# A recurrent stage: the decay as exact bf16 parts, box moves by DMA, and one gate product a step

## The edit

- **Decay.** The decay comes in as one column per chunk, [128, 8]. POOL makes -relu of it and splits it into three bf16 parts that add up to it (six small instructions). PE transposes the [128, 24] parts into PSUM once, ACT copies them to `decay_t` [24, 128]. The moving operand `t_rem16` [24, 512] holds the remaining steps, with zeros in all rows but those of its chunk, so one product of 24 rows in bf16 adds the decay of one chunk. The load of the decay row and POOL's work on it (L1329) go.
- **Box moves.** ACT takes the Ln of `box_xy` in one instruction of 128 partitions. Eight DMAs on SP's queue do the moves; SP waits for `box_wh`, then for the Ln. The context and later weights are loaded after them. DVE waits for the DMAs in place of ACT's copies.
- **Order at the start.** PE does `r_v(0)` between `r_k(0)` and `r_k(1)`. After `r_k(3)` in step 0 it waits for the first sine and cosine and issues three products whose result nobody reads.
- **Gates.** One gate product a step in steps 1 to 8 (GATES = 8), after `r_decay` and `r_k`; `box_relu` once a step on each engine; `log_g` from step 6; `r_out` from step 9, with ten buffers `y_sb`.
- **ACT's order.** `r_e(n+2)` now stands before `r_er1(n)`.

```diff
+LOG_STEPS = 6 ; GATES = 8 ; Y_BUFFERS = 10
...
 SP, after the rkvo loads:
+            def box_moved(k, t):
+                for h in range(2):
+                    for bh in range(2):
+                        r = 32 * (2 * bh + h)
+                        sp.dma_start(box_half(angle, h)[64 * bh + 32 * k:64 * bh + 32 * k + 32], t[r:r + 32])\
+                            .then_inc(s.box_in[h], 16)
+            sp.wait_ge(s.box_wh, 1)
+            box_moved(1, box_wh)
+            sp.wait_ge(s.box_mv, 1)
+            box_moved(0, box_xy)
...
 PE:
-                mm(half(pA, h), decay_row[:, ch * P:(ch + 1) * P], rows(c("t_rem")[0:1], 8), start=False,
+                mm(half(pA, h), decay_t[:], rows(t_rem16[:, ch * S:(ch + 1) * S], 8), start=False,
...
+            nc.tensor.transpose(pD[0:3 * NCH, 0:64].bitcast(BF16), decay_16[:], ident16[:])
             r_k(0)
+            r_v(0)
             r_k(1)
-            r_v(0)
             r_v(1)
...
                 r_r(n)
                 if n + 2 < RWKV_STEPS:
                     r_v(n + 2)
-                if 1 <= n <= BOX_STEPS:
-                    box_product(2 * n - 2)
                 if n >= 1 and n + 2 < RWKV_STEPS:
                     r_decay(n + 2)
                 if n + 3 < RWKV_STEPS:
                     r_k(n + 3)
-                if 1 <= n <= BOX_STEPS:
-                    box_product(2 * n - 1)
-                if n > BOX_STEPS:
+                if n == 0:
+                    pe.wait_ge(s.box_sin, 2)
+                    pe.wait_ge(s.decay_t, 1)
+                    for _ in range(3):
+                        mm(half(pD, 0), mean_w, half(x, 0))
+                if 1 <= n <= GATES:
+                    box_product(n - 1)
+                if n > GATES:
...
 ACT:
+            act.wait_ge(s.decay_p, 1)
+            nc.scalar.activation(decay_t[:], pD[0:3 * NCH, 0:64].bitcast(BF16), ACT.Copy)
...
             mix(0)
-            box_moved(0, box_xy, ACT.Ln)
+            nc.scalar.activation(box_xy, box_xy, ACT.Ln).then_inc(s.box_mv, 1)
             mix(1)
-            box_moved(1, box_wh, ACT.Copy)
...
                 r_inverse(n - 1)
-                if 2 <= n <= BOX_STEPS + 1:
-                    box_relu(2 * n - 3)
                 if n + 2 < RWKV_STEPS:
                     r_eu(n + 2)
                 r_er(n)
-                r_er1(n)
-                if n <= BOX_STEPS:
-                    box_relu(2 * n - 2)
                 if n + 2 < RWKV_STEPS:
                     r_e(n + 2)
+                r_er1(n)
+                if n <= GATES:
+                    box_relu(n - 1)
                 if LOG_STEPS <= n < LOG_STEPS + 8:
                     log_g(n - LOG_STEPS)
...
 DVE:
-                if 3 <= n <= BOX_STEPS + 2:
-                    box_relu(2 * n - 5)
+                if 3 <= n <= GATES + 2:
+                    box_relu(n - 3)
...
-                if 2 <= n <= BOX_STEPS + 1:
-                    box_relu(2 * n - 4)
```

More of the change, by code:

```diff
@@ L35 @@
 WEIGHTS_BY = (0, 1, 2, 2, 2, 3, 3, 3)
-BOX_STEPS = 4
-LOG_STEPS = 5
+GATES = 8
+LOG_STEPS = 6
+Y_BUFFERS = 10
 PI_IN = 0.03141592
-CONST_COLS = dict(ident=128, mean=128, t_rem=64, head_mask=4, q_delta=16)
+CONST_COLS = dict(ident=128, mean=128, t_rem=64, head_mask=4, q_delta=16, chunk=8)
 PAR_COLS = dict(br=8, bk=8, bv=8, u=8, bo=1, xbq=8, xbk=8, xbv=8, xbo=1, bg=2, wg=32, abq=1, abk=1, abv=16,
-                box_n=32)
+                box_n=32, decay=8)
 def offsets(cols):
@@ L60, with build_program @@
     pass
-def build_program(nc, xT, ctxT, boxes, rkvo, decay, par_in, const_in, xw_in, ffn_in, l1_in, out, g_scratch):
+def build_program(nc, xT, ctxT, boxes, rkvo, par_in, const_in, xw_in, ffn_in, l1_in, out, g_scratch):
     with ExitStack() as ctx:
@@ L137, in build_program @@
         pairs = [t.rearrange("p (a c) -> p a c", a=2) for t in terms]
-        y_sb = [cb(HALF) for _ in range(6)]
-        decay_row = cb(NCH * P)[0:1]
+        y_sb = [cb(HALF) for _ in range(Y_BUFFERS)]
+        decay = sb("decay", [P, NCH])
+        decay_16 = sb("decay_16", [P, 3 * NCH], BF16)
+        decay_t = sb("decay_t", [3 * NCH, P], BF16)
+        t_rem16 = sb("t_rem16", [3 * NCH, NCH * S], BF16)
         ca = carver(arena_a)
@@ L209, in build_program @@
         s.w_in = [sem(f"w_in{j}") for j in range(4)]
-        s.decay_in = sem("decay_in")
+        s.decay_set = sem("decay_set")
+        s.decay_p = sem("decay_p")
+        s.decay_t = sem("decay_t")
+        s.box_in = [sem("box_in0"), sem("box_in1")]
         s.w_psum = sem("w_psum")
@@ L575, in r_out @@
                 if n < 2:
-                    pe.wait_ge(s.g_relu_dve, 2 * BOX_STEPS)
-                    pe.wait_ge(s.g_relu_act, 2 * BOX_STEPS)
+                    pe.wait_ge(s.g_relu_dve, GATES)
+                    pe.wait_ge(s.g_relu_act, GATES)
                 pe.wait_ge(s.y_done, n + 1)
-                mm(half(pD, h), w_o[ch], y_sb[n % 6], start=n < 2, stop=False, skip_group_check=True)\
+                mm(half(pD, h), w_o[ch], y_sb[n % Y_BUFFERS], start=n < 2, stop=False, skip_group_check=True)\
                     .then_inc(s.o_acc, 1)
+            pe.wait_ge(s.decay_set, 7)
+            pe.wait_ge(s.box_n, 1)
+            nc.tensor.transpose(pD[0:3 * NCH, 0:64].bitcast(BF16), decay_16[:], ident16[:]).then_inc(s.decay_p, 1)
             r_k(0)
+            r_v(0)
             r_k(1)
-            r_v(0)
             r_v(1)
@@ L1005, in _ @@
                 nc.scalar.activation(t, t, ACT.Ln).then_inc(s.box_ln, 1)
+            act.wait_ge(s.decay_p, 1)
+            nc.scalar.activation(decay_t[:], pD[0:3 * NCH, 0:64].bitcast(BF16), ACT.Copy).then_inc(s.decay_t, 1)
             act.wait_ge(s.box_q, 1)
@@ L1014, in mix @@
                         .then_inc(s.mix_next, 1)
-            def box_moved(k, t, function):
-                for h in range(2):
-                    for bh in range(2):
-                        r = 32 * (2 * bh + h)
-                        nc.scalar.activation(box_half(angle, h)[64 * bh + 32 * k:64 * bh + 32 * k + 32], t[r:r + 32],
-                                             function).then_inc(s.box_mv, 1)
             mix(0)
             act.wait_ge(s.box_xy, 1)
-            box_moved(0, box_xy, ACT.Ln)
+            nc.scalar.activation(box_xy, box_xy, ACT.Ln).then_inc(s.box_mv, 1)
             mix(1)
-            act.wait_ge(s.box_wh, 1)
-            box_moved(1, box_wh, ACT.Copy)
             def box_sines():
@@ L1322, in _ @@
             pool.wait_ge(s.const_in, 16)
+            g.tensor_tensor(t_rem16.rearrange("p (c t) -> p c t", c=NCH), cols(c("chunk")[0:3 * NCH], S),
+                            rows(c("t_rem")[0:3 * NCH], NCH), ALU.mult).then_inc(s.decay_set, 1)
             pool.wait_ge(s.par_in, 16)
+            g.tensor_scalar(decay[:], p("decay"), 0.0, -1.0, ALU.max, ALU.mult).then_inc(s.decay_set, 1)
+            for i in range(3):
+                part = decay_16[:, NCH * i:NCH * i + NCH]
+                pool.wait_ge(s.decay_set, 2 + 2 * i)
+                g.tensor_copy(part, decay[:]).then_inc(s.decay_set, 1)
+                if i < 2:
+                    pool.wait_ge(s.decay_set, 3 + 2 * i)
+                    g.tensor_tensor(decay[:], decay[:], part, ALU.subtract).then_inc(s.decay_set, 1)
             for i, w in enumerate((wg_sin, wg_cos)):
@@ L1941, in constants @@
         q_delta=q[:, None] % 16 == np.arange(16)[None],
+        chunk=q[:, None] % NCH == np.arange(NCH)[None],
     )
@@ L1972 @@
         box_n=boxes.reshape(4, 4, 4, 16, 2, 2).transpose(0, 5, 3, 4, 1, 2).reshape(P, 32),
+        decay=chunked(a["L0_attn_time_decay"]),
     )
@@ L1988 @@
     arrays = dict(xT=x_t, ctxT=ctx_t, boxes=boxes.reshape(4, 256, 2, 2).transpose(0, 3, 2, 1).reshape(8, HALF), rkvo=rkvo,
-                  decay=a["L0_attn_time_decay"][None, :], par=par, const=constants(), xw=xw, ffn=ffn,
+                  par=par, const=constants(), xw=xw, ffn=ffn,
                   l1=l1)
```

17 lines of the change are left out of this document (7 added, 10 removed).

## The program it belongs to

```python
def _L0_attn_ref(x, ...):                      # 16 heads of 64 = 1024 channels
    R, K, V = (time_interp(x, eps) @ W.T + b for each of r, k, v)
    w = relu(time_decay)
    W = -w * (t - arange(1, t + 1))            # decay: channel times steps that remain
    e  = exp(clip(W + K, -20, 10))
    eu = exp(clip(U + K, -20, 10))
    A = shift(cumsum(e * V)) + eu * V
    B = shift(cumsum(e)) + eu
    return (sigmoid(R) * A / B) @ Wo.T + bo

def _L0_xattn_ref(queries, keys, values, boxes, ...):
    emb = box_relational_embedding(boxes)      # sin and cos of logs of box differences and sizes
    g = relu(einsum('bnmd,hd->bhnm', emb, Wg) + bg)
    mn = softmax(log(clip(g, 1e-6)) + q k / 8)
    return (mn @ v) @ Wo.T + bo

x = x + _L0_attn_ref(_layernorm(x), ...)
x = x + _L0_xattn_ref(_layernorm(x), ctx, ctx, boxes, ...)
```

## Where the time went without the edit

| | |
|---|---|
| median of 3 runs | 379.1 us (374.66 to 380.24) |
| the profiled execution | 379.22 us, its span 377.3 us |
| mean granted TensorE clock | 0.913 of full speed |
| PE, DVE, ACT, POOL busy | 86%, 75%, 60%, 22% of the span |
| the recurrent stage | from the first key product at 18.39 us to the residual L1529 at 131.35 us |

### Its profile

How to read it: one execution, slowest core, us unless ns; L and a number is a source line. 1 busy time by engine, 2 the same in 40 slices (tenths; PEclk the granted TensorE clock), 3 DMA queues, 4 the chain that set the end, 5 groups by cost and what they waited for, 6 DMA issues and landing times.

```text
span 377.3 us, 8282 instructions
## 1 busy us (share of the span) xinstructions
PE 323.6 (86%) x3415; PEld 187.0 (50%) x3415; DVE 283.3 (75%) x425; ACT 225.1 (60%) x369; POOL 84.8 (22%) x75
## 2 busy tenths in 40 slices
PE   5179799999999699999999899966678999999992
PEld 1023233333323257778777775322224676776881
DVE  2869767888899847987987845688833778998456
ACT  2984976588898642645455555578733446555321
POOL 3200343456566300000730000000002333321000
PEclk9756799999999899999999999995698999999757
DMA  5940000006898880000000000000000021200001
GB/s 163 392 174 0 1 1 2 0 0 72 94 187 112 103 327 2 3 2 2 3 2 2 2 3 2 1 0 0 0 0 0 10 39 30 39 10 3 2 2 56
DMA packets 31110, 17.35 MB, mean 46 GB/s; under 512 B 26337, under 2 KB 28641, under 8 KB 30434
## 3 DMA queue, kind: packets, MB, share of 16 engines
q1 hardware_dynamic: 31074, 16.84, 19.4%
HBM read 11.59 MB, written 5.24 MB: 45 GB/s over the span
## 4 chain that ended last, share of the span: by engine, by line
PE 57%; DVE 19%; ACT 16%; issue 6%; DMA 1%; DVEq 0%; SPq 0%; ACTq 0%
PE psum L456 51%; PE psum L837 3%; PE psum L644 2%; ACT arena_b L1242 2%; DVE arena_b L1511 1%; ACT psum L1074 1%; ACT arena_b L1078 1%; ACT arena_b L1058 1%; ACT psum L1069 1%; DVE arena_a L1598 1%; ACT logg L1021 1%; ACT arena_b L1064 1%; DVE arena_a L1583 1%; DVE small L1588 1%; DVE arena_a L1590 1%
## 5 line engine op out<-in xcount | busy, mean ns | idle before, releaser
L1336 POOL TENSOR_TENSOR arena_a<-arena_a,arena_b 128x1024 f32<-128x1024 f32 x15 | 31.8, 2121 | 62.0 <-DVE arena_b L1485 62.0
L456 PE MATMUL psum<-arena_b 64*64 64x9 f32 (+2 forms) x804 | 38.8, 286 | 2.7 <-ACT arena_b L1215 1.6
L1497 DVE TENSOR_TENSOR_SCAN arena_a<-arena_b,psum 128x512 f32<-128x512 f32 x32 | 37.4, 1206 | 0.4
L456 PE MATMUL psum<-xc,logg 128*128 128x512 f32 x32 | 20.2, 718 | 10.2 <-DVE sq L1471 10.2
L456 PEld LDWEIGHTS psum<-arena_b 64*64 64x64 f32 (+2 forms) x804 | 19.5, 137 | 18.1 <-issue 16.2
L1781 DVE TENSOR_REDUCE small<-psum 128x16 f32<-128x1024 f32 x16 | 19.6, 1224 | 11.8 <-PE psum L456 11.3
L1242 ACT ACTIVATE arena_b<-psum 128x512 f32<-128x512 f32 x32 | 17.6, 595 | 16.4 <-PE psum L837 16.4
L456 PE MATMUL psum<-arena_a 64*64 64x64 f32 (+1 forms) x576 | 25.4, 266 | 0.5 <-DVE arena_a L1618 0.5
L456 PE MATMUL psum<-xn,logg 128*128 128x512 f32 x32 | 19.8, 705 | 5.4 <-DVE arena_b L1511 5.4
L456 PEld LDWEIGHTS psum<-arena_a 64*64 64x64 f32 (+1 forms) x576 | 13.9, 141 | 16.6 <-issue 12.9
L1492 DVE SCALAR_TENSOR_TENSOR arena_b<-psum,par,arena_b 128x1024 f32<-128x1024 f32 x16 | 20.4, 1276 | 0.2
(11 more groups left out here) (232 smaller groups left out, 717.6 us busy)
## 6 DMA issues: line engine op xcount, KB each, us to landing
g_scratch<-arena_a SPq DMA_DIRECT2D x64, 64.0 KB, 2.6
logg<-g_scratch SPq DMA_DIRECT2D x4, 1024.0 KB, 5.5
logg<-in_rkvo SPq DMA_DIRECT2D x8, 256.0 KB, 4.4
xw<-in_xw SPq DMA_DIRECT2D x1, 2048.0 KB, 10.3
ffn_w<-in_ffn SPq DMA_DIRECT2D x1, 576.0 KB, 11.2
x<-in_xT SPq DMA_DIRECT2D x2, 256.0 KB, 3.1
arena_a<-in_ctxT SPq DMA_DIRECT2D x1, 512.0 KB, 5.9
l1w<-in_l SPq DMA_DIRECT2D x1, 512.0 KB, 11.9
```

The costliest lines, as they stand in the source:

```text
L456: return nc.tensor.matmul(o, l, r, start=start, stop=stop, **kw)
L1336: g.tensor_tensor(two, two, pairs[n % 3][:, :, HALF + 1:], ALU.add).then_inc(s.ab_done, 1)
L1497: return v_.tensor_tensor_scan(sums[n % 3][:, i * HALF:(i + 1) * HALF], pairs[n % 3][:, i, 0:HALF], scan_mask, 0.0, ALU.add, ALU.mult)
```

## Measured

Faster: a run takes 3.5% less time than it did.

The changed kernel took 365.19 us (median of four, 364.24 to 365.80) beside 379.3 for the kernel before: a ratio of 0.965 (0.957 to 0.973). Forecast were 373.6, so the gain of 14 us was more than twice the 5.6 that the sum gave, and the time lies under the range. In later executions the kernel before took 373.6 to 375.4 in 46 of 55 and some 5 us more in the other nine; of the first four three took the 5 more. Beside the later ones the changed kernel took 363.47 (361.37 to 364.47), a ratio of 0.970 (0.966 to 0.974).

What follows compares the result with a forecast made beforehand. Limits were ACT's queue at the start, PE in four gate steps, ACT and DVE in the rest. Start gain 6.0 less 0.4 in gate steps, nothing elsewhere, took 379.2 to 373.6 us; range 366.5 to 380.5.

Steps and rivals of the forecast that it cites:

- the sum: Whole kernel: 6.0 gained up to the second divisor less 0.4 in the gate steps, 5.6 us in all.
- The base of the sum: The profiled execution of the kernel before, 379.22 us, taken to lie at the median of the runs shown, 379.1.
- The late steps: Steps behind the gate steps: left at 5.21 us each, no gain, with -1.5 to +1 over four steps.
- The start: Start to second divisor: ACT's queue limits; `d(1)` at 45.3 against 51.28, a gain of 6.0 us.
- The moves: Box DMAs at the start: 0.46 us each to issue, 2.4 to transfer, landing at 21.0, costing nothing.
- the cover of 2.4 us: Start: slack hiding the box transfer, used up if a DMA takes 4.8 us; beyond that each microsecond counts whole.
- The gate steps: Eight steps with a gate product: 5.97 us each, 7.11 with a log; 51.2 against 50.8 before, no gain.
- the loop: Gate steps: ACT-PE circle of exponential, decay, `r_k`, gate product, relu and next inverse, 5.97 us, longer than PE's work.
- The decay product's pitch: Gate steps: the bf16 decay product estimated at 0.33 us, against 1.12 for the f32 product.
- The first one: Rival: DVE's own work sets gate steps at about 5.3 us and the logs hide; 365 us, chance 0.12.
- The falling clock: Rival: PE's clock falls in gate steps, some 3 us a step, making the kernel slower; 388 us, chance 0.09.
- The other two rivals: Start gives 2 to 4 us less, 377, chance 0.11; decay product not cheaper, 381, chance 0.06.

Runs made afterwards that it cites:

- a_decay_f32: The changed kernel with the transposed decay and its masked moving operand kept in float32 instead of bf16: 377.44 us, ratio to before 1.010.
- a_half_first: a_relu_late with the box DMAs sorted by half, both parts of half 0 first: 353.47 us, ratio to before 0.946.
- a_warm_start: a_half_first with eight more unread products in PE's waits of the start: 354.22 us.
- a_relu_late: The changed kernel with ACT's gate relu moved behind the next step's reciprocal and first exponential: 355.90 us, ratio to before 0.952.
- a_no_unread: The changed kernel without the three unread products behind the fourth key product and without their waits: 365.18 us.
- a_er1_first: The changed kernel with ACT's addition of one put back before the second exponential of the step two ahead: 368.22 us; a later run of it, 368.37.
- a_four_old: The changed kernel with two gate products in each of steps 1 to 4 and ACT's order of before in those steps: 359.41 us.
- a_half_tail: a_half_first with one unread product of 256 columns in PE's wait ahead of the last attention tiles: 355.81 us.

## Afterwards

### Why the prediction was wrong, point by point

**The base of the sum: the step that failed most.** The sum was made against one profiled execution of 379.22 and took everything behind the stage along as a constant. That execution had 13.7 us at half clock near its end; four of the 18 traces have that (tails of 28.6 to 28.8), the other 14 take 23.6 to 23.8. In most executions before is a kernel of 374.2. Against that base the same sum gives 368.6, and the changed kernel, at 363.5 to 365.2, gained 9 to 11 us, not 14: the rest of the miss, 3.4 to 5.1, lies in the stage. Of its 55 later executions 46 ran without the 5 us: they come from the executions that happened to stand for it, and are not shown to be the change's. Why some have them stays open. I had compared the profiled time with the median of the runs shown, and both had the fall. The two ends of those executions, 374.66 and 380.24, were in the table; a row of the clock over the last 25 us would have shown where such 5 us can come from.

**The late steps, left at 5.21, came to 4.81.** The text named the cause (`er1` leaves ACT's chain) and then took nothing for it. Undoing that one line gave 5.15 and put the stage end 2.0 later. A part of the diff that shortens a chain which the profile shows as last has to be given its length, up to where another engine is full; here the instruction has 0.66, and 0.34 to 0.40 a step came through before PE and DVE were full. The room for it came from the decay: with the dear product PE alone needs 5.54 (a_decay_f32). So the cheaper decay helps the late steps too, where the text had it help only the steps with gate products.

**The start: right in kind, 1.5 too small.** The moves were priced well: 2.4 us forecast, 2.4 on the page after:

```profile
logg<-arena_a SPq DMA_DIRECT2D x8, 128.0 KB, 2.4
```

The Trainium skill, "DMA: Bandwidth & Descriptors", section "Anatomy of one DMA — SWDGE (gpsimd) path", gave an estimate of 2.3, and the trace's 2.4 lies near it; the page's fit is for DMAs issued through GpSimd, while these went over SP's queue. Each move took 5.06 / 8 = 0.63 to issue, not the 0.46 of the loads, so the angles began at 21.96, not 21.0, and d(0) was at 38.98 for 38.0. ACT came sooner than forecast: `er1(0)` 29.85 for 31.8, for the clock rose at 23.4 us, inside the first products, and `r_k(2)` and `r_r(0)` took 1.10 and 1.12 where the sum had 2.04 each. The two met, and the reciprocal came at 39.70, which waits for DVE by 0.59; the forecast was 41.1, with DVE done long before. That the cover of 2.4 us was used up was shown by a_half_first and a_warm_start. Of the 1.57 at d(1), 1.4 are there already at the reciprocal.

**The gate steps: mechanism right, size nearly.** 5.97 and 7.11 were forecast, 5.90 and 6.94 came; 50.07 for 51.2. The waits stand where the text put them. With the relu out of the loop (a_relu_late) the step falls to what PE and DVE need, and a dearer decay (a_decay_f32) lengthens it by 0.74, the difference of the two decay products. For PE alone the text had 5.2 where its own terms add up to 5.46 at most; it needs 5.27. The decay product's pitch, from 65.26 to 65.57, is 0.31; the estimate was 0.33.

**The rivals.** The first one's number, 365, is the time that came, but its mechanism isn't there: the steps lay 5.90 apart and not 5.3. That is luck. DVE's pace became the limit only in a_relu_late, together with PE's, at 5.27. The falling clock was not seen in the changed kernel's gate steps: 1.00 from 38 us to 245. So the clock that goes back and forth, of which the Trainium skill tells in "TensorE: Matmul & The Clock Gate", section "A second HAM failure mode: psum-queue depth-cycling", was not met in these steps. In a_no_unread, in a_decay_f32 and in four of the five traces of a_er1_first and its variant the clock did fall in the second step with a gate product and a log, for 3.4 us, which cost 1.65 us (in a_decay_f32 in a late step too); the rival had a real mechanism at a tenth of its price, whose sum, 373.6 + 15, is 388.6. That the late steps before had 1.00 throughout holds from 95 to 120 us; behind 124 the row beside it has 0.52. The other two rivals did not come in the changed kernel: the moves landed in 2.4 us and the unread products were over by 39.3, before d(0) let PE go on, and the decay product took 0.38 for 1.12.

**What I would not have seen.** The forecast put the change's three parts into one sum, and one of them is a loss: one gate product a step, without the relu's move, ends the stage 2.8 us later than two a step with ACT's old order in those steps (a_four_old). The decay, the box moves and the late steps carried it.

### What to carry to other kernels

Before a sum is made against one execution, look at the granted clock over its whole span and at the spread of the runs: a stretch at half clock that other executions lack is no part of what the change can move, and it may be as large as the gain. When work is spread over more steps of a loop between two engines, ask which queue has to wait for it in each step; here the split paid only after the waiting relu stood behind what the next step needs. And where a line of the diff takes an instruction out of the chain that ends last, price it, even if it looks like a detail of order.

### What the runs showed of the hardware

- The same kernel, with the same wait of 0.78 us on PE at the same time, goes on at 2.4 GHz in one execution and at 1.2 GHz for 13.7 us in another (a_er1_first_again and a_er1_first), with PE busy throughout the slow stretch (10.00 of 10.00 us in the kernel before). By their times, the fall came in 5 of 12 executions of this kernel and, with one product of 0.60 us in the wait, in none of 11 beside them.
- A product of 24 rows in float32 takes what one of 128 rows takes (1.12 us for 512 columns); in bf16 it takes 0.38, and the next starts 0.31 behind it.
- A DMA from one part of SBUF to another took 0.63 us to issue on SP, a weight load 0.46; two issues fewer ahead of half 0 let VectorE begin 1.25 us sooner.
- What a stage gains does not reach the time unchanged: from its end to the last softmax reduction the same code took 215.8 to 218.4 us, in the main by how long the clock lay at 0.50 in between (17.1 us in a_half_first: 215.82; 20.5 in before: 217.28; 23.9 in the changed kernel: 217.92; 27.3 in a_half_tail: 218.17).
